# Smaller first loads, later combination of the output weights, and another order of the early layer norms

## The edit

The first loads (token weights, first pixel group) are split into halves and steps, and later pixel groups into halves; the text is loaded in two parts. The one-hot matrix of positions has a load of its own. There are 16 warm-up products instead of 24. Both token products of group 0 come before the first setup product; the combination of the output weights comes behind the first token products of group 1 and the first transposes, in other PSUM banks. GpSimd's `ln2` of a group comes one tick earlier by name: behind the scatter, and ahead of that tick's `ln1` sets. VectorE takes the statistics of groups 4 and 5 at the end of tick 0.

```diff
-WARM = 24
+WARM = 16
+TXT_SPLIT = 7
...
-        INNER_READY, BIAS_READY, COMBINED_READY = 2, 8, 19
+        INNER_READY, BIAS_READY, COMBINED_READY = 2, 13, 19
...
-            sp.dma_start(tokw[:], tok_wt).then_inc(tok_in, 16)
+            def half(g, k):
+                v = slice(2 * k, 2 * k + 2)
+                sp.dma_start(px[g][:, v], xp[:, GS * g + 2 * k:GS * g + 2 * k + 2]).then_inc(px_in[2 * g - 2 + k], 16)
+
             for k in range(2):
-                v = slice(2 * k, 2 * k + 2)
-                sp.dma_start(px[0][:, v], xp[:, v]).then_inc(px_first[k], 16)
-                if k == 0:
-                    sp.dma_start(pa[:], pack_a.rearrange("(c p) n -> p c n", p=P)).then_inc(a_in, 16)
+                c = slice(FC // 2 * k, FC // 2 * k + FC // 2)
+                sp.dma_start(tokw[:, c], tok_wt[:, c]).then_inc(first_in[k], 16)
+                sp.dma_start(px[0][:, 0, c], xp[:, 0, c]).then_inc(first_in[k], 16)
+            sp.dma_start(px[0][:, 1], xp[:, 1]).then_inc(step_in, 16)
+            sp.dma_start(px[0][:, 2:GS], xp[:, 2:GS]).then_inc(rest_in, 16)
+            sp.dma_start(pa[:], pack_a.rearrange("(c p) n -> p c n", p=P)).then_inc(a_in, 16)
             sp.dma_start(pqk[:], pack_qk.rearrange("(c p) n -> p c n", p=P)).then_inc(qk_in, 16)
+            half(1, 0)
+            sp.dma_start(cst[:], consts).then_inc(consts_in, 16)
             sp.dma_start(pb[:], pack_b.rearrange("(c p) n -> p c n", p=P)).then_inc(b_in, 16)
-            sp.dma_start(cst[:], consts).then_inc(consts_in, 16)
-            for g in range(1, IMG_GROUPS - 1):
-                sp.dma_start(px[g], xp[:, GS * g:GS * g + GS]).then_inc(px_in[g], 16)
-            sp.dma_start(h_all[:, T_IMG:STEPS, :], txt).then_inc(txt_in, 16)
+            half(1, 1)
+            half(2, 0)
+            half(2, 1)
+            sp.dma_start(h_all[:, T_IMG:GS * TXT_SPLIT, :], txt[:, 0:GS * TXT_SPLIT - T_IMG]).then_inc(txt_in[0], 16)
             sp.wait_ge(tok_done, 2)
-            sp.dma_start(px[3], xp[:, GS * 3:GS * 3 + GS]).then_inc(px_in[3], 16)
+            half(3, 0)
+            half(3, 1)
+            sp.dma_start(h_all[:, GS * TXT_SPLIT:STEPS, :], txt[:, GS * TXT_SPLIT - T_IMG:STEPS - T_IMG]
+                         ).then_inc(txt_in[1], 16)
...
+            pool.wait_ge(pos_ready, 1)
+            pool.wait_ge(hot_in, 16)
+            nc.gpsimd.tensor_copy(pos_sel[:], pos_hot[:]).then_inc(pos_ready, 1)
+            pool.wait_ge(pos_ready, 2)
             pool.wait_ge(pad_ready, 1)
             pool.wait_ge(consts_in, 16)
-            pool.wait_ge(pos_ready, 1)
-            nc.gpsimd.tensor_copy(pos_sel[:], cst[0:POS_ROWS, C_POS:C_POS + T_IMG]).then_inc(pos_ready, 1)
-            pool.wait_ge(pos_ready, 2)
...
             def tick(g, par):
-                if not isinstance(g, int) or 2 <= g <= GROUPS + 1:
-                    pool_ln2(pool, g - 2, par)
                 if not isinstance(g, int) or 3 <= g:
                     pool_scatter(pool, g - 3, 1 - par)
+                if not isinstance(g, int) or 1 <= g <= GROUPS:
+                    pool_ln2(pool, g - 1, 1 - par)
                 if isinstance(g, int) and g < IMG_GROUPS:
                     for i in ln1_in_tick[g]:
                         pool_ln1(pool, i)
...
+            act.dma_start(pos_hot[:], consts[0:POS_ROWS, C_POS:C_POS + T_IMG]).then_inc(hot_in, 16)
...
+            dve.wait_ge(h_sum, 2)
+            dve_stats1(dve, 0)
+            dve.wait_ge(setup_pe, 3)
+            for v in (slice(M_Q1, M_K2 + R), slice(M_Q2, M_END)):
+                step(nc.vector.tensor_copy(a_h[:, :, v], psum[:, 3:5, v]))
+                dve.wait_ge(setup_dve, n[0])
+                step(nc.vector.tensor_tensor(a_l[:, :, v], psum[:, 3:5, v], a_h[:, :, v].bitcast(F32), ALU.subtract))
+            dve.wait_ge(consts_in, 16)
+            nc.vector.tensor_copy(carry[:], cst[:, C_CAP:C_CAP + E]).then_inc(carry_ready, 1)
+            step(nc.vector.tensor_copy(tri[:], cst[:, C_TRI:C_TRI + P]))
             dve.wait_ge(b_in, 16)
...
-            dve.wait_ge(h_sum, 2)
-            dve_stats1(dve, 0)
-            dve.wait_ge(setup_pe, 3)
...
             dve.wait_ge(setup_pe, 4)
-            bias_rows = bank_o[1][0:BIAS_ROWS, :].rearrange("p (k n) -> p k n", k=2)
+            bias_rows = bank_g[0:BIAS_ROWS, :].rearrange("p (k n) -> p k n", k=2)
...
                 if isinstance(g, int) and g == 0:
-                    dve.wait_ge(txt_in, 16)
-                    dve_stats1(dve, 2)
                     dve_inverse(dve, g)
...
                 if isinstance(g, int) and g < IMG_GROUPS:
-                    for i in ln1_in_tick[g][1 if g == 0 else 0:]:
+                    for i in ln1_in_tick[g]:
                         if ln1_sets[i][0] < IMG_GROUPS:
                             dve.wait_ge(h_sum, 2 * ln1_sets[i][0] + 2)
+                        else:
+                            dve.wait_ge(txt_in[ln1_sets[i][-1] // TXT_SPLIT], 16)
                         dve_stats1(dve, i)
...
         def pe_tok(pe, g, k):
-            if g == 0 and k == 0:
-                pe.wait_ge(tok_in, 16)
-            pe.wait_ge(px_first[k] if g == 0 else px_in[g], 16)
-            if g == 1:
-                pe.wait_ge(setup_dve, COMBINED_READY)
+            if g == 0 and k == 1:
+                pe.wait_ge(rest_in, 16)
+            elif g >= 1:
+                pe.wait_ge(px_in[2 * g - 2 + k], 16)
...
+                    if g == 0 and k == 0 and jj == 0 and c % (FC // 2) == 0:
+                        pe.wait_ge(first_in[c // (FC // 2)], 32)
+                    if g == 0 and k == 0 and jj == 1 and c == 0:
+                        pe.wait_ge(step_in, 16)
...
             pe_tok(pe, 0, 0)
+            pe_tok(pe, 0, 1)
             pe.wait_ge(a_in, 16)
...
             last.then_inc(setup_pe, 1)
-            pe_tok(pe, 0, 1)
             pe.wait_ge(qk_in, 16)
...
+            pe_tok(pe, 1, 0)
+            pe.wait_ge(consts_in, 16)
+            pe_t1(pe, 0)
             pe.wait_ge(b_in, 16)
             pe.wait_ge(setup_dve, BIAS_READY)
             for c in range(DC):
-                nc.tensor.matmul(bank_o[0][:, 0:D], uu[:, c, :], pb[:, c, W_O:W_O + D], start=(c == 0),
+                nc.tensor.matmul(bank_p[0][:, 0:D], uu[:, c, :], pb[:, c, W_O:W_O + D], start=(c == 0),
...
-            pe_tok(pe, 1, 0)
-            pe.wait_ge(consts_in, 16)
-            pe_t1(pe, 0)
             pe_tok(pe, 1, 1)
             pe_keys2(pe, 0)
```

More of the change, by code:

```diff
@@ L133, in attention @@
         pos_r, pos_sel = sb("pos_r", [POS_ROWS, D], F32R), sb("pos_sel", [POS_ROWS, T_IMG], F32R)
+        pos_hot = sb("pos_hot", [POS_ROWS, T_IMG])
         px_a, px_b = (sb(f"px{i}", [P, GS, FC, P]) for i in range(2))
@@ L197, in attention @@
         keys = psum[:, 2:4, :].rearrange("p k (s b) -> p k s b", s=GS)
[L199 to L202, removed]
+        (consts_in, a_in, qk_in, b_in, alpha_in, pos_in, hot_in, stored, zero_out) = sems(
+            st, "consts_in", "a_in", "qk_in", "b_in", "alpha_in", "pos_in", "hot_in", "stored", "zero_out")
+        px_in = sems(st, *(f"px_in{g}_{k}" for g in (1, 2, 3) for k in range(2)))
+        first_in = sems(st, "first_in0", "first_in1")
+        step_in, rest_in = sems(st, "step_in", "rest_in")
+        txt_in = sems(st, "txt_in0", "txt_in1")
         pads_out = sems(st, "pads_out0", "pads_out1")
@@ L681, in _ @@
                                          ALU.subtract))
-            dve.wait_ge(consts_in, 16)
-            nc.vector.tensor_copy(carry[:], cst[:, C_CAP:C_CAP + E]).then_inc(carry_ready, 1)
-            step(nc.vector.tensor_copy(tri[:], cst[:, C_TRI:C_TRI + P]))
-            dve.wait_ge(h_sum, 2)
-            dve_stats1(dve, 0)
-            dve.wait_ge(setup_pe, 3)
[L688 to L691, removed]
             dve.wait_ge(setup_pe, 4)
-            bias_rows = bank_o[1][0:BIAS_ROWS, :].rearrange("p (k n) -> p k n", k=2)
+            bias_rows = bank_g[0:BIAS_ROWS, :].rearrange("p (k n) -> p k n", k=2)
             low = slice(BIAS_ROWS - 1, BIAS_ROWS)
-            step(nc.vector.tensor_copy(g_h[:], bank_o[0][:, 0:D]))
+            step(nc.vector.tensor_copy(g_h[:], bank_p[0][:, 0:D]))
             step(nc.vector.tensor_copy(g_bias[:], bias_rows))
             dve.wait_ge(setup_dve, n[0])
-            step(nc.vector.tensor_tensor(g_l[:], bank_o[0][:, 0:D], g_h[:].bitcast(F32), ALU.subtract))
+            step(nc.vector.tensor_tensor(g_l[:], bank_p[0][:, 0:D], g_h[:].bitcast(F32), ALU.subtract))
             step(nc.vector.tensor_tensor(g_bias[low], bias_rows[low], g_bias[low].bitcast(F32), ALU.subtract))
@@ L967, in _ @@
                 for k in range(2):
-                    last = nc.tensor.matmul(bank_o[1][0:BIAS_ROWS, D * k:D * k + D], bias_col[:, c, :],
+                    last = nc.tensor.matmul(bank_g[0:BIAS_ROWS, D * k:D * k + D], bias_col[:, c, :],
                                             pb[:, c, W_O:W_O + D], start=(c == 0 and k == 0),
```

## What the kernel has to compute

```python
h = concat([patches(x) @ W.T + b + pos, txt], axis=1)     # 128 x 48 x 256
a = layernorm(h)
Q, K = a @ WQ.T, a @ WK.T
invQ, invK = Q @ Winv.T, K @ Winv.T
z = cumsum(a, axis=1) / counts
fwd = (Q @ V_b * cumsum(K @ W_b, axis=1)) @ U_b.T + counts * bias_b
inv = (cumsum(invK @ V_b, axis=1) * (invQ @ W_b)) @ U_b.T + counts * bias_b
tri = (Q @ V_t * cumsum(K @ W_t, axis=1) * (z @ X_t)) @ U_t.T + counts * bias_t
h = h + (fwd + alpha_bi * inv + alpha_tri * tri) / counts @ WO.T
x2 = layernorm(h)
gate = x2 @ W_gate                                         # 8 experts, the best 2 kept
mask = softmax(where(gate >= second_best, gate, -inf))
h = h + mean_over_experts(mask * (relu(x2 @ W1 + b1) @ W2 + b2))
```

## The kernel as it stood

| What | Value |
| --- | --- |
| Median of 3 runs | 931.0 us (930.14 to 933.76) |
| Profiled execution | 929.98 us, span 927.9 us |
| TensorE busy | 840.3 us, 91% of the span |
| VectorE, ScalarE, GpSimd busy | 566.7, 383.8, 385.6 us |
| Mean granted TensorE clock | 0.944 of full |
| Longest TensorE wait, for the first list of an expert | 31.5 us |

### One profiled run, no edit

How to read it: one execution, slowest core, us unless ns; L and a number is a source line. 1 busy time by engine, 2 the same in 40 slices (tenths; PEclk the granted TensorE clock), 3 DMA queues, 4 the chain that set the end, 5 groups by cost and what they waited for, 6 DMA issues and landing times. The chain is left out here.

```text
span 927.9 us, 19863 instructions
## 1 busy us (share of the span) xinstructions
PE 840.3 (91%) x5492; PEld 755.1 (81%) x5493; DVE 566.7 (61%) x1330; ACT 383.8 (41%) x929; POOL 385.6 (42%) x464
## 2 busy tenths in 40 slices
PE   7899879999622899999999999999999999999993
PEld 6677657777521899999999999999999999999982
DVE  1356778788540765775585577558557657755551
ACT  0133456676320443534444444443435444444440
POOL 1012177777770233533363353336335335333333
PEclk9999989899655999999999999999999999999996
DMA  9503022332354144325224322522432533223222
GB/s 345 220 1 127 24 104 106 136 118 108 127 156 160 56 91 93 47 46 136 47 46 112 70 46 46 136 46 46 101 81 46 125 57 47 46 47 47 46 35 23
DMA packets 51271, 81.18 MB, mean 87 GB/s; under 512 B 5184, under 2 KB 43040, under 8 KB 50592
## 3 DMA queue, kind: packets, MB, share of 16 engines
q0 software_dynamic: 19584, 26.67, 17.2%
q1 hardware_dynamic: 30256, 52.87, 17.1%
q10 hardware_dynamic: 1392, 1.19, 0.5%
HBM read 45.32 MB, written 35.38 MB: 87 GB/s over the span
## 5 line engine op out<-in xcount | busy, mean ns | idle before, releaser
L1344 PE MATMUL bank<-w2hl,hh 128*128 128x512 f32 x800 | 286.1, 399 | 3.5 <-DVE y L1281 3.5
L1169 POOL DMA_INDIRECT out<-y,meta_i x104 | 168.5, 1620 | 263.2 <-DVE y L1288 241.1
L1329 PE MATMUL bank<-xh,w1h 128*128 128x256 f32 (+1 forms) x832 | 235.2, 283 | 6.5 <-issue 4.9
L1329 PE MATMUL bank<-xl,w1h 128*128 128x256 f32 (+1 forms) x832 | 236.3, 284 | 0.0
L1329 PE MATMUL bank<-xh,w1l 128*128 128x256 f32 (+1 forms) x832 | 235.6, 283 | 0.0
L1220 ACT ACTIVATE hid<-bank,b_s 128x256 f32<-128x256 f32 (+1 forms) x416 | 170.7, 463 | 137.6 <-PE bank L1329 124.1
L1346 PE MATMUL bank<-w2hl,hl 128*128 128x256 f32 x800 | 224.5, 281 | 0.0
L1344 PEld LDWEIGHTS bank<-w2hl,hh 128*128 128x128 f32 x800 | 151.1, 189 | 36.8 <-issue 2.7
L1329 PEld LDWEIGHTS bank<-xh,w1h 128*128 128x128 f32 x832 | 159.3, 191 | 10.2 <-issue 8.4
L1252 DVE TENSOR_TENSOR xl<-bank,xh 128x512 fp32r<-128x512 f32 x53 | 36.6, 691 | 201.7 <-ACT xh L1201 201.4
L1329 PEld LDWEIGHTS bank<-xh,w1l 128*128 128x128 f32 x832 | 158.2, 190 | 0.0
(11 more groups left out here) (151 smaller groups left out, 1054.1 us busy)
## 6 DMA issues: line engine op xcount, KB each, us to landing
raw<-in_w SPq DMA_DIRECT2D x16, 1024.0 KB, 7.4
xe<-expert_lists SPq DMA_DIRECT2D x53, 265.0 KB, 2.8
out<-h_all SPq DMA_DIRECT2D x12, 512.0 KB
h_all<-in_txt SPq DMA_DIRECT2D x1, 4096.0 KB, 27.7
px<-in_xp SPq DMA_DIRECT2D x2, 1536.0 KB, 12.8
out<-y,meta_i POOLq DMA_INDIRECT x104, 3.8
px<-in_xp SPq DMA_DIRECT2D x2, 768.0 KB, 9.6
raw<-in_xp SPq DMA_DIRECT2D x1, 1536.0 KB, 17.4
```

The lines of the kernel that those rows point to most:

```text
L1169: nc.gpsimd.indirect_dma_start(out=out, out_offset=bass.IndirectOffsetOnAxis(ap=meta_i[:, s:s + 1], axis=0), in_=y[:, s, :], in_offset=Non ...
L1329: last = nc.tensor.matmul(bank_s[c // 2][:, TILE * (c % 2):TILE * (c % 2) + n], w[:, d, P * c:P * c + P], x[:, d, 0:n], start=(d == 0 and ...
L1344: nc.tensor.matmul(bank_y[s][:], hh[:, c, P * s:P * s + P], w2hl[k][:, c, :], start=(c == 0), stop=False)
```

## Measured

Faster: a run takes 1.1% less time than it did.

The median went from 930.57 us to 920.59 us, four runs each; the ratio is 0.9888 with a 95% interval of 0.9859 to 0.9917. The profiled execution took 919.34 us with a span of 917.5 us (before 929.98 and 927.9). The mean granted TensorE clock is 0.947 (before 0.944), TensorE is busy for 836.2 us (before 840.3), and the longest wait of TensorE, for the first list of an expert, is 31.8 us (before 31.5).

The account below looks back on a forecast made before the run. Up to about 275 us a pipeline with TensorE and GpSimd both nearly full bounds the kernel; net gains of 7 us (start) and about 8 (ticks 2 and 3) take 15 off 931, giving 916 us, range 908 to 925.

Parts of the forecast that it names:

- The premise of the forecast: Up to about 275 us, TensorE and GpSimd nearly full; time cut from first ticks moves later scatters and experts by as much.
- The start (loads and setup): Loads and setup before the ticks: shorter load waits and covered combined weights, less one exposed wait, net gain 7 us.
- the first products: TensorE's 3.45 us wait for the first half of the pixels: smaller first loads were to save 3 us.
- the wait for the position selector: TensorE's 1.07 us setup wait: the selector's own load was to save 1 us.
- the wait of 2.37 for the combined weights: TensorE's setup wait for combined output weights: group 1's token products were to cover it, saving 2.4 us.
- slow products of 4.43 us: The twelve products behind the combined-weights wait: about 1.5 us to be saved.
- a newly exposed wait of 0.84 for the setup product: Value-and-inverse product in setup, with nothing left between it and its consumer: about 0.8 us lost.
- the forecast's way to a slower kernel: Nearly full GpSimd and delayed statistics eat the gain, fewer warm-up products lower the clock: 934 us; chance of slower 0.03.
- The statistics of two text groups: VectorE's statistics now stand ahead of tick 1's key sums: an estimated 2 us lost.
- Tick 2: One tick before tick 3's wait: the changed order was to save 2 us more.
- Tick 3: TensorE's 6.38 us wait for group 1's router norm nearly vanishes and the clock stays up: 8 us gained.
- The clock: TensorE's granted clock, 0.72 in 113 to 125 us before, was to stay up, within the 8 us gain.

## Review

### Why the direction and the range were right, and the size was not

The forecast was 916 us, 15 us off 931, with a range from 908 to 925. The kernel took 920.59 us, 10 less than before. A tick below is one step of the pipeline, in which one group of four time steps moves on; a lead is how much earlier than before TensorE comes to the same work.

**Main cause.** The kernel became 10 us faster because GpSimd's first scatter to the expert lists started 9.66 us earlier, at 111.79 instead of 121.45 us. From its second batch on, the chain of scatters takes the same 131.3 to 132.1 us up to the twelfth, in each of six kernels (before, after and four variants) whose second batch started anywhere from 119.2 to 134.4 us. The first list of an expert is read 29 to 30 us after the twelfth batch begins; after the change it was read 8.6 us earlier. So the end follows the start of the chain. Two runs show it from both sides, and in both TensorE's work up to 113 us stood where it stood after the change. When the last text norm, for which GpSimd still waited 8.67 us, was moved behind the first scatters, the first list came 7.2 us earlier and the kernel took 915.65 us instead of 920.59. When four unused operations stood ahead of the first scatter and moved it by 7.0 us, the first list came 6.8 us later and the kernel took 926.16.

The premise of the forecast, that time taken out of the first ticks moves every later scatter and with it the expert part, was thus right. What moved the first scatter were the statistics of groups 10 and 11, for which GpSimd waits ahead of it: VectorE had them ready 9.47 us earlier (106.41 instead of 115.88). TensorE had the same lead of 9.47 us at the output products of tick 3, where the work of tick 2 was behind both engines.

**The start (loads and setup), forecast as 7 us: right.** The first projection of group 0 moved from 50.57 to 43.63, by 6.9 us. The parts came out near their estimates: the first products 3.05 us earlier (3 expected); the wait for the position selector down from 1.07 to 0.36 (0.7 saved, 1 expected); the wait of 2.37 for the combined weights gone and their slow products of 4.43 us down to 2.86; and a newly exposed wait of 0.84 for the setup product (0.8 expected). Eight fewer warm-up products cost nothing visible: the first twelve products took 5.20 us, before 5.44, and the granted clock was 1.00 from 6 to 22 us. So the forecast's way to a slower kernel, a low clock from fewer warm-up products, didn't show.

**The statistics of two text groups, now ahead of tick 1's sums, forecast as 2 us lost: near.** TensorE's lead shrank by 1.7, from 6.9 us at the first projection to 5.24 at the first products of the last pixel group (78.57 before, 73.33 after). Among the new waits on the way are 0.43 us for the sums and 0.28 and 0.33 for normalised steps. That the statistics caused all of it is not shown: no run isolated this part.

**Tick 2, where the new order of norms was to save 2 us: twice that.** The lead grew from 5.24 to 9.47 us at the output products of tick 3 (112.20 before, 102.73 after). The two waits that went were only 2.08 us. The rest is time that this tick spent at a lower granted clock (0.88 in 101 to 113 us before, 1.00 in 91 to 103 after). With the new order of norms alone, in the kernel before, it took 926.26 us, 4.3 less, and the first scatter came 4.2 us earlier.

**Tick 3, forecast as 8 us for TensorE's wait of 6.38 us and its low clock: next to nothing of it arrived.** This is the step that failed. The forecast read the end from TensorE's wait. That wait did vanish, and TensorE got 16 us ahead. But the wait for the statistics of groups 10 and 11 stayed on GpSimd ahead of its first scatter, and the next norm for the router stood behind eight scatters. One tick later TensorE waited again and its lead was back to 10.2 us, 0.7 more than the 9.47 with which it had come into tick 3's output products. In the run that delayed the first scatter it waited 11.54 us there. The forecast had named GpSimd as nearly full, in its premise and as the strongest way to a slower kernel, and then still counted on TensorE's path.

**The clock, forecast to stay up in tick 3: only at first.** Where TensorE had waited, the clock was now 1.00 (101 to 113 us after the change). Behind waits of 1.75 and 0.77 us it then stood at 0.50 of full, the lower of its two levels (1.2 GHz), from 115 to 118 us, so that 113 to 125 us again shows 0.72, over other work than before. That TensorE worked at half speed here cost little, to judge by the 1.92 us that it then waited for GpSimd anyway.

**The sum.** Start, statistics and tick 2 were forecast as 7 - 2 + 2 = 7 us and brought 6.9 - 1.7 + 4.2, about 9.5; tick 3 was forecast as 8 and brought 0.7. So some 2 of the 7 us that were missing in tick 3 were made up by luck in tick 2. Without them the time would have come out near 923 us, still inside the range but close to its end.

How full GpSimd is could be seen in the trace of the kernel before: in the steady stretch it was busy for 9.27 us of 12, and nearly every scatter also had 0.30 us of idle time in front of it that nothing in the trace released. The Trainium skill, in "Perfetto Trace Analysis", section "What 'DMA-bound' means", says that a DMA-bound kernel can be bound by the sequencer of the issuing engine when its track is solid with DMA slices, and that such a slice is the generation of descriptors, not the move of the data. The trace comes near the first half: a batch of eight took about 10.9 us (111.79 to 122.64), the norm behind it 1.8, and a gap of 0.7 was all that was left of a 13.4 us tick. No run here shows what happens inside a scatter, most of which took 0.97 us.

**What stays open.** The span fell by 10.4 us, but the first list came only 8.6 us earlier; the remaining 1.8 us lie in the expert part. Its length from first list to end was 632.7 us before and 630.9 after, and over the six traces it grew, with one exception, with the time at which the first list came: 630.8 us where it came at 279.40, 632.7 where it came at 295.24. Why is not shown, and each length is that of a single execution. And the 2.49 us of idle time ahead of the first scatter after the change have no releaser in the trace. They were 1.32 before, 3.07 with the new order of norms alone, 0.20 behind the unused operations, and are not explained.

### What to carry to other kernels

When two engines are both nearly full, find out which one carries an unbroken chain to the next stage, and ask of each edit only what it does to the start of that chain. A wait on the other engine can be removed in full and come back one step later. An engine that runs a fixed program waits for its next line even when a later one is ready: look for long waits of the pacing engine for something that is needed much later.

### What the runs showed of the hardware

- An indirect scatter of 128 rows occupied GpSimd for 0.97 us in most cases, with 0.30 us of idle time between two of them; the first of a batch took 1.07 to 1.24 us (0.97 in the twelfth) and had a gap ahead of it that was 0.71 us most often and 0.38 to 1.63 from the second batch on.
- A power operation on GpSimd took 1.04 us in most cases for 4 elements in each partition, 1.67 for 8 and 2.30 for 12, which is 0.63 us more for every four. Four of 12 in a row took 9.52 us.
- The granted TensorE clock fell to 0.50, its lower level (1.2 GHz), for some 6 us (115 to 121, mean 0.52) behind two waits of 1.75 and 0.77 us, with TensorE busy throughout; in the run with the unused operations the same two waits (1.74 and 0.78) left it at 1.00, its upper level (2.4 GHz), from 113 to 121 us. What decides between the two was not found.
